# Attention plus mixture-of-experts FFN on eight cores: the first expert, the router and three quarters of FFN 2 in plain fp32, with v, gates and maxima placed anew

## The chip, the cores and the metric

The kernel runs on all 8 NeuronCores of one Trainium2 chip. Each core does the same program on its own 512 tokens, with no exchange between cores. The metric is the device time in microseconds of the slowest core.

## What is computed

The input x is (4, 1024, 128). It is normalised over its last axis, and the result xn feeds an attention block and a mixture-of-experts block; both are added to x. Cut to what matters:

```
xn  = layernorm(x)
# attention, 8 heads of 32, keys and values through a latent of 64
q   = xn @ Wq.T ; lat = xn @ Wkv_down.T ; k = lat @ Wk_up.T ; v = lat @ Wv_up.T
att = softmax(q k^T / sqrt(32)) v @ Wo.T
# experts: E = 8, F = 512; a ninth "expert" is the identity
probs = softmax(xn @ router_w + router_b)         # 9 columns, the best 2 are kept as gates
h   = gelu(xn @ w1[e]) ; y[e] = h @ w2[e]         # every expert is computed for every token
out = x + att + sum_e gates[e] * y[e] + gates[8] * xn
```

## The kernel before

A core holds all 1024 tokens of its batch (for k and v) and owns 512 of them. Everything is kept transposed: features on the 128 partitions, tokens along the free axis. PSUM is one tensor of eight banks of 512 fp32 columns. The order on every engine is written out by hand, and engines meet through semaphores.

**Two ways to multiply.** A product in fp32 is done either plain, as one fp32 matmul (two records in the trace), or split: each operand is cut into a high part (a cast to fp32r) and a low part (the difference), and `split3` issues three fp32r matmuls (low x high, high x high, high x low). The high parts are made by ScalarE, the low parts by VectorE or GpSimd.

**Start.** x, const (Wq, Wo, router) and kvw come in by DMA, then the experts' weights w_f[e] (512 KB each, w1 and w2 together). VectorE takes the moments of x, ScalarE a square root, VectorE a reciprocal; the normalised x is turned by TensorE (`turn_x`) in three pieces (256 and 256 own tokens, 512 others) and split into xhi and xlo. q, the router and `up(0)` follow. The router works with split operands and writes to bank 3.

**FFN stage.** Steps s = 0..35, four per expert (s = 4e + c). Step s does `up(s)` (chunk c of FFN 1 of expert e, into bank 0 or 1), GELU on ScalarE, and `down(s-4)` (a chunk of FFN 2, accumulated over four chunks in bank 2 or 3, `DOWN`). FFN 1 is always split. In FFN 2, chunks 0 and 1 are split (`SPLIT`: the low part of h by GpSimd for chunk 0, by VectorE for chunk 1), chunks 2 and 3 are plain. After the last chunk of expert e, `gate(e)` on VectorE multiplies by the broadcast gate row gbc[e], and GpSimd adds to acc. Units of attention are hung into the steps by the table `AT_STEP`: q, k (two halves), v (two halves), the turned gates, and 16 `max` units. A max unit is four small matmuls (four heads, 128 queries by 512 keys) into banks 4 to 7 and one `reduce_max` over 2048 columns on VectorE; the next one may write these banks only when VectorE has read them (`aux_read`).

**The gates' way.** VectorE picks the two best experts in chains of small operations (`route`, after steps 2, 3 and 4), TensorE turns the gates, VectorE copies them to gatesT, SyncE writes them to DRAM, waits, and reads them back broadcast to 128 partitions in three transfers (`gbc_in`: experts 0-1, 2-4, 5-8). SyncE works its list in order. Ahead of the gates stand the 12 transfers of `stack(qst, ..., 0)`, which wait for q_lo (`aux_read` at `count(("q",))`, that is 1); behind them stand 36 more.

**Attention stage.** For 16 pairs of head group and key chunk: four score matmuls, exps on ScalarE, four value matmuls, and on VectorE the running sum of the exps (`add_up`, 2048 columns, for the denominators). The scores of a chunk are released in three parts (`ST`: heads 0 and 1 in banks 0 and 1, head 2 in bank 4, head 3 in bank 5), so there are three exps per chunk. At the end the denominators are summed by TensorE, turned and inverted on VectorE, and the output is projected.

Of the kernel before, what the change touches and what calls it, by code (L numbers as in the profile page):

```python
# [5 lines left out]
B, T, D = 4, 1024, 128  # L6
# [13 lines left out]
WARM_UPS = (12, 2)  # L20
# [12 lines left out]

UP = (0, 1)
DOWN = (2, 3)
AUX = 4
PAIR = {("q",): 4, ("k", 0): 6, ("k", 1): 4, ("v", 0): 6, ("v", 1): 4}
WKV_BANK = 7
ST = ((0, (0, 1)), (4, (2,)), (5, (3,)))
# [7 lines left out]
SPLIT = {0: "pool", 1: "dve"}  # L47
NSPLIT = len(SPLIT)


def maxima(g):
# [12 lines left out]
AT_STEP[22] = [("turn", 0)]  # L64
# [11 lines left out]
def build(nc, x_d, xT_d, w_d, kvw_d, const_d, out_d):  # L76
    gates_d = nc.dram_tensor("gates_d", (E1 * OT, 128), fp32, kind="Internal").ap()
    ctx = ExitStack()
    with ctx:
# [9 lines left out]
        warm = sb("warm", [128, 4])  # L89
# [17 lines left out]

        with ExitStack() as part:
# [10 lines left out]

            same = x[:, OT:TT, :].rearrange("p t d -> p (t d)")  # L120
# [4 lines left out]
            kvw = sb("kvw", [R, D + 2 * H * HD], at=part)  # L125
# [4 lines left out]
            rw_hi = sb("rw_hi", [D, RWP], f32r, part)  # L130
            rw_lo = sb("rw_lo", [D, RWP], f32r, part)
# [22 lines left out]
        ones_set, eps_set, zeroed, ident_set, rank_set, rw_zeroed = (  # L154
            sem("ones_set"), sem("eps_set"), sem("zeroed"), sem("ident_set"), sem("rank_set"), sem("rw_zeroed"))
        ones_in = sem("ones_in")
        chain = sem("chain")
        var_set, std_set, recip_set, xn_set = sem("var_set"), sem("std_set"), sem("recip_set"), sem("xn_set")
        xn_act, x_turned, xhi_set, xlo_set = sem("xn_act"), sem("x_turned"), sem("xhi_set"), sem("xlo_set")
        wkv_done, wkv_hi_set, wkv_split = sem("wkv_done"), sem("wkv_hi_set"), sem("wkv_split")  # L160
        small_hi_set, rw_split, wq_split = sem("small_hi_set"), sem("rw_split"), sem("wq_split")
# [8 lines left out]
        turn_ready, gatesT_ready = sem("turn_ready"), sem("gatesT_ready")  # L170
# [16 lines left out]
        def sums_upto(i):  # L187

            g, c = divmod(i, KC)
            return LAST_SUMMED[0] * g + max(c, 1)  # L190
# [6 lines left out]

        X_PIECES = ((slice(0, W // 2), DOWN[0], slice(0, W // 2)), (slice(W // 2, W), DOWN[1], slice(0, W // 2)),
# [7 lines left out]
        def _(sp):  # L206
            xv = x_d.rearrange("(t p) d -> p t d", p=128)

# [3 lines left out]
            sp.dma_start(x[:, 0:2, :], xv[:, 0:2, :]).then_inc(x_in[0], 16)  # L212
# [3 lines left out]
            load_expert(1)  # L216
            sp.wait_ge(ones_set, 1)
            sp.dma_start(kst[3 * HD:3 * HD + 1, :, :, :].rearrange("p g h t -> p (g h t)").bitcast(fp32),
                         ones[0:G * HG * T // 128, :]).then_inc(ones_in, 16)
            load_expert(2)  # L220
# [31 lines left out]
        def _(pool):  # L252
# [627 lines left out]
```

## Time and profile before

| | |
|---|---|
| time, median of 2 runs | 137.93 us (137.85 to 138.0) |
| time of the profiled execution | 136.21 us |
| its span on the slowest core (core 2) | 133.9 us |
| spans of the eight cores | 132.2 to 133.9 us |
| TensorE busy | 117.7 us (88%) |
| VectorE busy | 101.1 us (76%) |
| ScalarE busy | 79.7 us (60%) |
| GpSimd busy | 43.8 us (33%) |
| stages in the trace | start to about 18.5, FFN to about 89, attention to about 127, end to 133.9 us |

The profile is one execution, seen on its slowest core, core 2. Busy shares are averages over stages with different limits. All instants below count from the start of the span. The time of the profiled execution lies 2.3 us above its span, since it also holds what lies around the recorded instructions.

### The profile page before, as it was taken

What the parts mean: (1) busy time and instruction counts of PE and PEld (TensorE: products, weight loads), DVE (VectorE), ACT (ScalarE), POOL (GpSimd) and SP (SyncE); (2) the same over time, 40 slices, a digit from 0 to 9 for tenths busy, and PEclk for the clock granted to TensorE, in tenths of its full rate; (3) what the DMA queues carried; (4) which work ended last, traced back from release to release, by engine and by line L of the source; (5) the groups of instructions that cost most, each with busy time, mean ns of one, the idle gap of its engine ahead of it and who ended that gap; (6) DMA issues with size and microseconds to landing.
All of it is one profiled execution on the core that took longest, in us unless ns stands there. A gap on an engine that the chain in (4) does not pass through costs nothing.

```text
span 133.9 us, 1664 instructions; the slowest of 8 cores (132.2 to 133.9 us)
## 1 busy us (share of the span) xinstructions
PE 117.7 (88%) x575; PEld 66.5 (50%) x575; DVE 101.1 (76%) x125; ACT 79.7 (60%) x135; POOL 43.8 (33%) x43
## 2 busy tenths in 40 slices
PE   6994759999888999799789998699999999999572
PEld 6864526896544655556346563353434332443130
DVE  0734917596758969897786969893999989999882
ACT  4323995984282556528355375149999996979200
POOL 2021236161067775894816539316000000000000
PEclk9999856998899999999999999999999999999999
DMA  3999996300079999459700000000000000000002
GB/s 94 187 280 328 339 338 206 96 2 0 6 150 250 375 251 244 110 136 208 167 0 0 0 0 0 0 5 2 0 0 0 0 0 5 0 0 2 0 0 78
DMA packets 5815, 12.92 MB, mean 96 GB/s; under 512 B 1132, under 2 KB 2544, under 8 KB 5680
## 3 DMA queue, kind: packets, MB, share of 16 engines
q1 hardware_dynamic: 5248, 12.29, 33.1%
q10 hardware_dynamic: 560, 0.53, 2.0%
q8 instruction: 4, 0.07, 0.2%
q14 instruction: 3, 0.02, 0.1%
HBM read 7.78 MB, written 0.28 MB: 60 GB/s over the span
## 4 chain that ended last, share of the span: by engine, by line
PE 56%; DVE 24%; DMA 7%; ACT 6%; issue 4%; SPq 1%; DVEq 0%
DVE sums L607 10%; PE psum L194 10%; PE psum L689 9%; DVE halfmax L527 9%; PE psum L196 8%; PE psum L195 8%; PE psum L774 7%; DMA w_f<-w_dram 7%; PE psum L797 6%; PE psum L748 5%; ACT P L413 2%; DVE denT L579 1%; ACT L358 1%; ACT L353 1%; DVE rden L587 1%
## 5 line engine op out<-in xcount | busy, mean ns | idle before, releaser
L527 DVE TENSOR_REDUCE halfmax<-psum 128x4 f32<-128x2048 f32 x16 | 36.7, 2291 | 10.3 <-PE psum L748 10.3
L413 ACT ACTIVATE P<-psum 128x512 f32<-128x512 f32 (+1 forms) x48 | 32.9, 740 | 7.6 <-PE psum L774 6.7
L388 ACT ACTIVATE hf<-psum 128x512 f32<-128x512 f32 x32 | 19.1, 598 | 14.6 <-PE psum L196 14.6
L261 POOL TENSOR_TENSOR w_lo<-w_f,w_hi 128x512 fp32r<-128x512 f32 (+1 forms) x16 | 16.1, 1008 | 32.6 <-ACT w_hi L330 27.1
L607 DVE TENSOR_TENSOR sums<-sums,P 128x2048 f32<-128x2048 f32 x11 | 25.2, 2291 | 1.0
L194 PE MATMUL psum<-xhi,w_lo 128*128 128x512 f32 x32 | 19.0, 595 | 4.2 <-POOL w_lo L261 2.5
L774 PE MATMUL psum<-qst,kst 97*128 97x512 f32 x64 | 20.7, 433 | 0.3 <-ACT P L413 0.3
L774 PEld LDWEIGHTS psum<-qst,kst 97*128 97x128 f32 x64 | 11.0, 188 | 16.0 <-ACT P L413 14.2
L689 PE MATMUL psum<-hf,w_f 128*128 128x512 f32 x32 | 17.4, 632 | 0.0
L797 PE MATMUL psum<-P,v 128*32 128x512 f32 x128 | 17.0, 604 | 0.0
L387 ACT ACTIVATE h_hi<-psum 128x512 fp32r<-128x512 f32 x16 | 9.6, 600 | 11.6 <-PE psum L196 11.6
L277 POOL TENSOR_TENSOR acc<-acc,yg 128x512 f32<-128x512 f32 x8 | 12.6, 1571 | 10.3 <-DVE yg L551 9.9
L196 PE MATMUL psum<-xlo,w_hi 128*128 128x512 f32 x32 | 13.4, 418 | 0.0
L195 PE MATMUL psum<-xhi,w_hi 128*128 128x512 f32 x32 | 13.1, 409 | 0.0
L748 PE MATMUL psum<-k_hi,q_hi 32*128 32x512 f32 x64 | 8.1, 498 | 4.5 <-DVE halfmax L527 4.1
L194 PEld LDWEIGHTS psum<-xhi,w_lo 128*128 128x128 f32 x32 | 6.3, 196 | 9.2 <-ACT hf L388 3.3
L261 POOL TENSOR_TENSOR h_lo<-hf,h_hi 128x512 fp32r<-128x512 f32 x8 | 10.2, 1276 | 0.0
L748 PEld LDWEIGHTS psum<-k_hi,q_hi 32*128 32x128 f32 x64 | 3.1, 182 | 10.8 <-DVE halfmax L527 6.2
L195 PEld LDWEIGHTS psum<-xhi,w_hi 128*128 128x128 f32 x32 | 6.4, 200 | 3.9 <-issue 3.2
L330 ACT CAST w_hi<-w_f 128x512 fp32r<-128x512 f32 x8 | 5.0, 621 | 4.6 <-DMA w_f<-w_dram 4.6
L194 PE MATMUL psum<-h_hi,w_lo 128*128 128x512 f32 x16 | 7.5, 472 | 0.0
L196 PEld LDWEIGHTS psum<-xlo,w_hi 128*128 128x128 f32 x32 | 6.3, 198 | 1.6
(119 smaller groups left out, 147.8 us busy)
## 6 DMA issues: line engine op xcount, KB each, us to landing
w_f<-w_dram SPq DMA_DIRECT2D x8, 512.0 KB, 10.2
kst<-k_hi SPq DMA_DIRECT2D x16, 128.0 KB, 5.9
qst<-q_hi SPq DMA_DIRECT2D x16, 64.0 KB, 2.8
gbc<-gates_d SPq DMA_DIRECT2D x1, 1024.0 KB, 11.5
kst<-k_lo SPq DMA_DIRECT2D x8, 128.0 KB, 5.9
gbc<-gates_d SPq DMA_DIRECT2D x1, 768.0 KB, 8.8
qst<-q_lo SPq DMA_DIRECT2D x8, 64.0 KB, 2.6
gbc<-gates_d SPq DMA_DIRECT2D x1, 512.0 KB, 6.1
```

The source lines that it names most:

```text
L194: nc.tensor.matmul(out, w_lo, m_hi, start=start, stop=False)
L195: nc.tensor.matmul(out, w_hi, m_hi, start=False, stop=False)
L196: return nc.tensor.matmul(out, w_hi, m_lo, start=False, stop=stop)
L261: return nc.gpsimd.tensor_tensor(out, whole, high.bitcast(fp32), ALU.subtract)
L388: nc.scalar.activation(hf[:, e % 2, c, :], src, ACT.Gelu).then_inc(gelu_done, 1)
L413: nc.scalar.activation(P[i % PB][:, heads[0]:heads[0] + n, :], psum[:, bank:bank + n, :], ACT.Exp, scale=SCALE).then_inc(exp_done, 1)
L527: nc.vector.reduce_max(halfmax[:, g, kh, :, qt], psum[:, AUX:AUX + HG, :], AX.X).then_inc(aux_read, 1)
L607: nc.vector.tensor_tensor(sums[:, g], (P[(i - 1) % PB] if c == 1 else sums[:, g])[:, :, :], P[i % PB][:, :, :], ALU.add).then_inc(dve_sums, 1)
L689: last = nc.tensor.matmul(out, w_f[:, e, F + 128 * c:F + 128 * c + 128], hf[:, e % 2, c, :], start=c == 0, stop=c == FC - 1)
L748: last = nc.tensor.matmul(psum[:, AUX + h, :], q_hi[rows, g, 128 * qt:128 * qt + 128], k_hi[rows, g, W * kh:W * kh + W], start=True, stop= ...
L774: last = nc.tensor.matmul(psum[:, bank + j, :], kst[:, g, h, 128 * c:128 * c + 128], qst[:, g, h, :], start=True, stop=True)
L797: last = nc.tensor.matmul(psum[rows, PS_O[g], :], v[:, c, 128 * g + HD * h:128 * g + HD * h + HD], P[i % PB][:, h, :], start=c == 0, stop= ...
```

## The change

The change touches six places:

- **First expert.** Both products of expert 0 are plain fp32, from w_f and a whole copy xf of the turned x, so neither its high nor its low parts are made. Its weights come in two transfers of 256 KB. The two own pieces of x are copied whole to xf by ScalarE; xhi and xlo are then made from xf by VectorE.
- **Router.** Four plain fp32 matmuls from xf, ahead of `up(0)`; the logits go to bank 6. The order is now router, `up(0)`, `up(1)`, q. The inverse deviation is exp(-0.5 ln(var + eps)) on ScalarE, and three table loads stand where four stood.
- **v and gates.** v is made in four units of two token tiles (after steps 7, 11, 15 and 19), each in the DOWN bank that is idle at that place. The unit `("v", g)` with g of 1 to 3 waits for `yg_done >= g`, that is for `gate(g-1)`. The gates are turned in bank 3. `aux_read` counts q, k, k and the 16 maxima only, and the stacking of q on SyncE waits for the second k.
- **Maxima.** They are spread over steps 6 to 33, some of them behind `down` of a step (the half steps in `MAX_STEPS`).
- **FFN 2.** Only chunk 0 of experts 1 to 7 is split; chunks 1, 2 and 3 are plain.
- **Attention.** The exps of a chunk are two of 1024 columns instead of one of 1024 and two of 512 (`ST`); the values of chunk i-2 come behind all scores of chunk i. The last running sum is done in two halves of the columns.

```
-ST = ((0, (0, 1)), (4, (2,)), (5, (3,)))
+ST = ((0, (0, 1)), (4, (2, 3)))
-SPLIT = {0: "pool", 1: "dve"}
+SPLIT = {0: "pool"}
+def split_of(e, c):
+    return SPLIT.get(c) if e else None
-READ = ([("q",), ("k", 0), ("k", 1), ("gates",)] + maxima(0) + maxima(1)[:1] + [("turn", 0)] + maxima(1)[1:]
-        + [("turn", 1)])
+READ = [("q",), ("k", 0), ("k", 1)] + maxima(0) + maxima(1)
-AT_STEP = {0: [("q",)], 1: [("other",)], 3: [("k", 0)], 4: [("k", 1)], 5: [("v", 0)], 6: [("v", 1)], 7: [("gates",)]}
-MAX_STEPS = (7, 9, 10, 12, 14, 16, 17, 19, 21, 23, 24, 26, 28, 30, 31, 33)
+AT_STEP = {2: [("other",)], 3: [("k", 0)], 4: [("k", 1)], 6: [("gates",)], 7: [("v", 0)], 11: [("v", 1)],
+           15: [("v", 2)], 19: [("v", 3)], 23: [("turn", 0)]}
+MAX_STEPS = (6, 8, 9.5, 11.5, 13, 15, 17, 18.5, 20.5, 22.5, 24, 26, 28, 29.5, 31.5, 33)
-FIRST_SCORES = {S + 1: (0,), S + 3: (1, 2)}
+FIRST_SCORES = {S + 1: (0,), S + 3: (1,)}
-ROUTE = {2: "probabilities", 3: "first", 4: "second"}
+ROUTE = {2: "first", 3: "second"}
...
 # SyncE
-            sp.dma_start(kvw[:, :], kvw_d).then_inc(kvw_in, 16)
-            sp.dma_start(x[:, OT:TT, :], xv[:, OT:TT, :]).then_inc(x_in[2], 16)
-            load_expert(0)
+            sp.dma_start(const[:, :], const_d).then_inc(const_in, 16)
+            sp.dma_start(kvw, kvw_d).then_inc(kvw_in, 16)
+            sp.dma_start(w_f[:, 0, 0:F], w_d[0][:, 0:F]).then_inc(w_in[0], 16)
+            sp.dma_start(w_f[:, 0, F:2 * F], w_d[0][:, F:2 * F]).then_inc(w2_first, 16)
             load_expert(1)
...
-            sp.wait_ge(aux_read, count(("q",)))
+            sp.wait_ge(aux_read, count(("k", 1)))
             stack(qst, (q_hi, q_lo), 0, (0, 0, 1))
-            sp.wait_ge(aux_read, count(("gates",)))
+            sp.wait_ge(gatesT_set, 1)
             sp.dma_start(gates_d, gatesT[:, :]).then_inc(gates_out, 16)
...
 # TensorE
             def up(s):
...
+                if e == 0:
+                    nc.tensor.matmul(psum[:, UP[s % 2], :], w_f[:, 0, w], xf[:, :], start=True,
+                                     stop=True).then_inc(up_done, 1)
+                    return
...
                 elif kind == "v":
-                    bank = PAIR["v", g]
-                    wait_read(("k", g))
+                    if g == 0:
+                        pe.wait_ge(gatesT_set, 1)
+                    else:
+                        pe.wait_ge(yg_done, g)
                     w = slice(H * HD, 2 * H * HD)
-                    for t in range(4):
+                    for t in range(2):
...
             for i in range(G * KC):
-                for part in range(NS):
-
-                    if i >= 2 and part == NS - 1:
-                        values(i - 2)
-                    if i:
+                if i:
+                    for part in range(NS):
                         scores(i, part)
+                if i >= 2:
+                    values(i - 2)
...
 # VectorE
-                nc.vector.tensor_tensor(sums[:, g], (P[(i - 1) % PB] if c == 1 else sums[:, g])[:, :, :],
-                                        P[i % PB][:, :, :], ALU.add).then_inc(dve_sums, 1)
+                before = P[(i - 1) % PB] if c == 1 else sums[:, g]
+                for cols in HALF if (g, c) == (G - 1, LAST_SUMMED[G - 1]) else (slice(0, W),):
+                    nc.vector.tensor_tensor(sums[:, g, :, cols], before[:, :, cols], P[i % PB][:, :, cols],
+                                            ALU.add).then_inc(dve_sums, 1)
```

How the order moves, at two places. The first is ScalarE's start, from the copies of the two own pieces of x (256 columns each) on; the cast of the other half of the tokens, `xhi` with 512 columns, ends the second list. hf and h_hi are the GELU of one chunk, w_hi the high part of an expert's w1 (512 columns) or w2. Before:

```order
L324 CAST xhi<-psum 128x256 x2
L330 CAST w_hi<-w_f 128x512
L319 ACTIVATE rstd<-mv,eps 128x4
L352 CAST wkv_hi<-psum 128x512
L353 ACT_TABLE_LOAD
L353 ACTIVATE warm<-ones 128x1
L365 CAST q_hi<-psum 128x1024
L357 ACTIVATE prob<-prob 128x36
L358 ACT_TABLE_LOAD
```

And now, on the same engine and at the same place:

```order
L332 COPY xf<-psum 128x256 x2
L325 ACTIVATE rstd<-mv,eps 128x4
L327 ACTIVATE rstd<-rstd 128x4
L356 ACTIVATE prob<-prob 128x36
L357 ACT_TABLE_LOAD
L387 ACTIVATE hf<-psum 128x512
L338 CAST w_hi<-w_f 128x512
L395 CAST wkv_hi<-psum 128x512
L387 ACTIVATE hf<-psum 128x512
L364 CAST q_hi<-psum 128x1024
L387 ACTIVATE hf<-psum 128x512
L377 CAST xhi<-psum 128x512
```

The router's exp and the last table load now come before the first GELU, and the first cast of weights is that of expert 1 (its w_f[1]), behind that GELU.

The second place is TensorE in steps 10 to 12, between two max units (L748 before, L766 now). wkv_hi and wkv_lo with 256 columns are a v unit, hf,w_f is a plain chunk of FFN 2. Before, steps 10 to 12 read:

```order
L748 MATMUL psum<-k_hi,q_hi 128x512 x4
L689 MATMUL psum<-hf,w_f 128x512
L194 MATMUL psum<-xhi,w_lo 128x512
L195 MATMUL psum<-xhi,w_hi 128x512
L196 MATMUL psum<-xlo,w_hi 128x512
L689 MATMUL psum<-hf,w_f 128x512
L194 MATMUL psum<-xhi,w_lo 128x512
L195 MATMUL psum<-xhi,w_hi 128x512
L196 MATMUL psum<-xlo,w_hi 128x512
L748 MATMUL psum<-k_hi,q_hi 128x512 x4
```

And now, from `up(11)` to the max of step 11.5:

```order
L203 MATMUL psum<-xhi,w_lo 128x512
L204 MATMUL psum<-xhi,w_hi 128x512
L205 MATMUL psum<-xlo,w_hi 128x512
L203 MATMUL psum<-wkv_hi,xlo 128x256
L204 MATMUL psum<-wkv_hi,xhi 128x256
L205 MATMUL psum<-wkv_lo,xhi 128x256
L203 MATMUL psum<-wkv_hi,xlo 128x256
L204 MATMUL psum<-wkv_hi,xhi 128x256
L205 MATMUL psum<-wkv_lo,xhi 128x256
L706 MATMUL psum<-hf,w_f 128x512
L766 MATMUL psum<-k_hi,q_hi 128x512 x4
```

Six matmuls of v, which stood in steps 5 and 6 before, now stand in step 11, behind a wait for the first gated expert.

## Rows read from the trace of the kernel before

**Rows 1.** Busy time by stretch (us; engines with their instruction counts; PEclk is the granted clock)

```profile
11.60:14.10 2.50, 0.02 (x1) 0.00 (x0) 1.08 (x3) 1.95 (x4) 1.26 (x1) 1.00 1.04 320
15.40:22.20 6.80, 5.16 (x14) 3.05 (x13) 3.27 (x5) 6.32 (x13) 3.15 (x3) 0.50 0.90 309
44.30:89.10 44.80, 40.67 (x172) 23.81 (x172) 36.89 (x27) 22.73 (x42) 27.20 (x22) 1.00 0.41 105
```

**Rows 2.** The timeline of ScalarE and VectorE at the start (start us, us)

```profile
14.85 1.00 ACT L365 CAST q_hi<-psum 128x1024 fp32r<-128x1024 f32 x1
...
16.02 1.21 DVE L455 TENSOR_TENSOR q_lo<-psum,q_hi 128x1024 fp32r<-128x1024 f32 x1
...
17.87 0.59 ACT L388 ACTIVATE hf<-psum 128x512 f32<-128x512 f32 x1
18.35 0.62 ACT L330 CAST w_hi<-w_f 128x512 fp32r<-128x512 f32 x1
...
20.77 0.69 DVE L455 TENSOR_TENSOR xlo<-psum,xhi 128x512 fp32r<-128x512 f32 x1 [3.53 <-ACT xhi L324]
```

**Rows 3.** DMA issues: the first expert, the first two, the first gates; us to landing

```profile
w_f<-w_dram SPq DMA_DIRECT2D x1, 512.0 KB, 9.6
...
w_f<-w_dram SPq DMA_DIRECT2D x2, 512.0 KB, 10.1
...
gbc<-gates_d SPq DMA_DIRECT2D x1, 512.0 KB, 6.1
```

**Rows 4.** The timeline of SyncE: stacking of q (12 issues), then the gates

```profile
17.26 1.22 SPq L228 DMA_DIRECT2D qst<-q_hi  x2
...
24.89 0.59 SPq L228 DMA_DIRECT2D qst<-q_lo  x1
33.72 0.39 SPq L234 DMA_DIRECT2D gates_d<-gatesT  x1
35.09 1.30 SPq L238 DMA_DIRECT2D gbc<-gates_d  x3
```

**Rows 5.** VectorE's small operations beside GpSimd's (timeline)

```profile
26.17 1.29 POOL L261 TENSOR_TENSOR w_lo<-w_f,w_hi 128x512 fp32r<-128x512 f32 x1 [3.88 <-ACT w_hi L330]
26.29 1.22 DVE L491 TENSOR_TENSOR key<-key,rank 128x36 f32<-128x36 f32 x1
...
30.60 0.20 DVE L491 TENSOR_TENSOR key<-key,rank 128x36 f32<-128x36 f32 x1
```

**Rows 6.** The chain that ended last, in the FFN stage (start us, us, what)

```profile
38.24 2.30 DVE halfmax L527
...
42.86 0.86 PE psum L689 x2
43.72 0.24 PE psum L194
...
44.42 0.43 PE psum L748 x4
44.85 0.43 PE psum L194
```

**Rows 7.** Who TensorE waited for between 32 and 90 us (us, times, longest)

```profile
PE psum L748 <- DVE halfmax L527: 4.1, 5, 1.1
```

**Rows 8.** The timeline at the start of the attention stage

```profile
89.14 2.47 PE L774 MATMUL psum<-qst,kst 97*128 97x512 f32 x6
```

**Rows 9.** The chain that ended last, in the attention stage

```profile
102.49 1.12 PE psum L774 x4
103.61 1.00 PE psum L797 x8
...
109.95 2.30 DVE sums L607
...
126.84 0.68 PE psum L811 x8
```

More of the change, by code:

```diff
@@ L118, in build @@
             x = sb("x", [128, TT, D], at=part)
-            same = x[:, OT:TT, :].rearrange("p t d -> p (t d)")
+            xf = sb("xf", [D, W], at=part)
             stats = sb("stats", [128, TT, 6], at=part)
@@ L196, in split3 @@
             return nc.tensor.matmul(out, w_hi, m_lo, start=False, stop=stop)
+        own = [x_d[W // 2 * j:W // 2 * j + W // 2].rearrange("(p t) d -> p t d", p=128) for j in range(2)]
         X_PIECES = ((slice(0, W // 2), DOWN[0], slice(0, W // 2)), (slice(W // 2, W), DOWN[1], slice(0, W // 2)),
@@ L390, in gelu @@
                     high_w1(e + 1)
-                if c == 1:
+                if c == 1 and e:
                     high_w2(e)
-            for s in range(S + FC):
-                if 0 < s < S:
+            gelu(0)
+            act.wait_ge(wkv_done, 1)
+            nc.scalar.copy(wkv_hi[:, :], psum[:, WKV_BANK, :]).then_inc(wkv_hi_set, 1)
+            gelu(1)
+            unit("q")
+            for s in range(2, S + FC):
+                if s < S:
                     gelu(s)
-                for u in AT_STEP.get(s, ()):
+                for u in AT_STEP.get(s, []) + AT_STEP.get(s + 0.5, []):
                     unit(*u)
-                if s == 0:
-                    gelu(s)
-            nc.scalar.activation(warm[:, 3:4], ones[:, 0:1], ACT.Exp)
+            nc.scalar.preload_act_table_set("natural_log_exp_and_others")
             for i in range(G * KC):
@@ L552, in gate @@
                                         ALU.mult).then_inc(yg_done, 1)
-            for s in range(S + FC):
+            shift_logits()
+            low_x(0)
+            low_x(1)
+            dve.wait_ge(rstd_set, 2)
+            norm(range(OT, TT))
+            dve.wait_ge(wkv_hi_set, 1)
+            low(wkv_lo[:, :], psum[:, WKV_BANK, :], wkv_hi[:, :]).then_inc(wkv_split, 1)
+            dve.wait_ge(exped, 1)
+            link(nc.vector.reduce_sum(top[:, :], prob[:, :, :], AX.X))
+            link(nc.vector.reciprocal(top[:, :], top[:, :]))
+            link(nc.vector.tensor_tensor(prob[:, :, :], prob[:, :, :], bc, ALU.mult))
+            unit("q")
+            for s in range(2, S + FC):
                 e, c = divmod(s, FC)
-                if s == 0:
-                    shift_logits()
-                    dve.wait_ge(wkv_hi_set, 1)
-                    low(wkv_lo[:, :], psum[:, WKV_BANK, :], wkv_hi[:, :]).then_inc(wkv_split, 1)
                 for u in AT_STEP.get(s, ()):
@@ L567, in _ @@
                     route(ROUTE[s])
+                for u in AT_STEP.get(s + 0.5, ()):
+                    unit(*u)
             gate(E - 1)
@@ L655, in router @@
             def router():
+                pe.wait_ge(const_in, 16)
                 for t in range(OT):
-                    cols = slice(128 * t, 128 * t + 128)
-                    last = split3(psum[:, DOWN[1], RWP * t:RWP * t + RWP], xhi[:, cols], xlo[:, cols], rw_hi[:, :],
-                                  rw_lo[:, :])
+                    pe.wait_ge(xf_set, t // 2 + 1)
+                    last = nc.tensor.matmul(psum[:, LOGITS_BANK, RWP * t:RWP * t + E1], xf[:, 128 * t:128 * t + 128],
+                                            const[:, QW + WOW:QW + WOW + E1], start=True, stop=True)
                 last.then_inc(logits_set, 1)
@@ L776, in scores @@
                 last.then_inc(st_ready, 1)
-            for s in range(S + FC):
-                if 0 < s < S:
+            router()
+            up(0)
+            up(1)
+            unit("q")
+            for s in range(2, S + FC):
+                if s < S:
                     up(s)
@@ L782, in _ @@
                     unit(*u)
-                if s == 0:
-                    up(s)
                 if s >= FC:
                     down(s - FC)
+                for u in AT_STEP.get(s + 0.5, ()):
+                    unit(*u)
                 for part in FIRST_SCORES.get(s, ()):
@@ L829, in _ @@
                 if i == KC + 2:
-                    wait_read(("turn", 1))
+                    pe.wait_ge(maxT_set, 2)
                     denominators(0, KC - 1, PS_D[0][0], slice(0, W), True, True)
```

228 lines of the change are left out of this document (105 added, 123 removed).

## The prediction

> **What bounds the kernel now.** I read the spans of the cores first (132.2 to 133.9 us, one picture), then the chain that ended last, then the waits, then stretches of the timeline, since each stage has a limit of its own.
>
> In the FFN stage the chain is TensorE almost throughout: a plain chunk is 0.86 us, one matmul of a split product 0.23 (so 0.70 for three), a max unit 0.43 plus 0.20 on the matmul behind it [rows 6]. It leaves TensorE only where a max unit must wait for VectorE's 2.30 us reduction; TensorE lost 4.1 us to that in five waits [rows 7]. From 44.3 to 89.1 us TensorE was busy 40.7 of 44.8 us [rows 1]. Counting that stretch by units gives 19 ups, 12 split and 12 plain chunks, 13 maxima, a turn and two scores: 13.3 + 8.4 + 10.3 + 8.5 + 0.8 = 41.3, and with the 4.1 of waits 45.4. My prices are 0.6 us too long over such a stretch, which I take off below.
>
> In the attention stage a chunk takes TensorE 1.12 + 1.00 = 2.12 us [rows 9]. VectorE adds in 2.30; it waits for the exps of chunk 9 until 109.95, and from there to 126.84 it sets the pace [rows 9]. The fence between the stages is the last part of the first scores, recorded at 89.14 [rows 8]; from it to the end of the span are 44.8 us.
>
> **Start.** Before, VectorE finishes the third piece of xlo at 21.46 [rows 2]; k, and with it the whole FFN stage, hangs on it. The diff removes the split of w1[0], the router's split, and two steps of ScalarE before the first GELU. What ScalarE meets next is the cast of w1[1], which now stands behind GELU 0 and ahead of everything else. Expert 0 landed 9.6 us after its issue, and the first two 10.1 on the median, so expert 1 took 10.6 [rows 3]; issued at 3.0, it was there at 13.6. The bytes ahead of it are the same afterwards, so I keep 13.6. Behind it come the cast, wkv, GELU 1, q (1.00), GELU 2 and the third xhi; steps of 512 columns follow each other every 0.48 to 0.5 us though each lasts 0.6 [rows 2]. On VectorE q_lo (1.21) and xlo (0.69) follow q_hi: 13.6 + 2.5 + 1.2 + 0.7 + 0.1 gives X = 18.1. The first GELU itself should end near 12.7 (the router's logits, three small steps of about 0.2, the exp, a table load), 0.9 us ahead of expert 1: that is the cover for the new ln/exp pair and for the later first table. Gain 3.4 us; bounds 2.0 (x of the other tokens or the first half expert late, cover gone) and 4.4 (expert 1 not waited for).
>
> **Where the 3.4 us meet the gates.** The text that decides is small: SyncE now waits for the second k before it stacks q, and the gates stand behind those 12 issues. Before, the stacking ran from 17.26 to 25.48 and was over 8 us before the gates were ready at 33.72 [rows 4]; it cost them nothing. Now, from X: k on TensorE 1.4, k_hi 1.0, k_lo 1.2, the second half of the routing 2.2 and the second k_lo 1.2 follow on VectorE, so the second k is read at X + 7.25. Two issues take 1.22 us and a gap, that is 0.63 each, 12 take 7.6 (before, 8.2 with one long one) [rows 4]. Gates to DRAM until the read back is issued: 35.09 - 33.72 = 1.37 [rows 4]. The first broadcast lands 6.1 us later [rows 3], and the gate product takes 0.7.
>
> One cost is added. A routing operation of 36 columns took 1.22 us while GpSimd split a weight, and 0.20 alone [rows 5]; GpSimd's next split now falls on the second routing. The trace bounds this at 0 and 1.0 per meeting; I take 0.4. The Trainium skill, "SBUF — State Buffer", section "SBUF: two separate sides", makes it an exclusive lock: a VectorE operation with two SBUF inputs blocks fully until GpSimd's operation ends. The long row agrees. By that rule a worst meeting costs the whole of a 1.29 us split, and the sum below would be 0.9 us longer than mine; by the lone row, 0.4 shorter.
>
> So the first gate product ends at 18.1 + 7.25 + 0.4 + 7.6 + 1.37 + 6.1 + 0.75 = 41.6 us. Until now nothing on TensorE asked for it before step 12. Now v unit 1 of step 11 does, and all of TensorE is queued behind it, VectorE's maxima too. TensorE gets there at X plus: two k units and eight ups and one split chunk (39 matmuls, 9.0), half-size v 0.7, six plain chunks 5.2, three maxima 1.95, the turned gates and a wait for the second k 0.7: 17.6, that is at 35.7 us. **It stands still for 5.9 us.**
>
> **The rest of the FFN stage.** From there: three v units 2.1, 19 plain chunks 16.3, 6 split 4.2, 20 ups 14.0, 13 maxima at 0.63 to 0.65 8.45, a turn and two scores 0.8, together 45.9. Two maxima need 0.5 + 2.3 + 0.1 = 2.9 us from start to start. The new spacing gives 2.75 once, 1.35 once (31.5 to 33, only one split chunk between them), else 2.9 to 4.3: waits of 0.15 + 1.55 = 1.7 instead of 4.1. This is where VectorE's eight missing splits and the even spacing pay; the 9 chunks that turned from split to plain cost 9 x 0.16 = 1.4, already in the counts. With the 0.6 of correction the fence would stand at 41.6 + 45.9 + 1.7 - 0.6 = 88.6 us.
>
> **The clock.** Before, TensorE ran dry for 2.5 us from 11.6, and from 15.4 to 22.2 its granted clock was 0.50, the level of 1.2 GHz, while it was busy 5.16 of 6.8 us [rows 1]. A stall of 5.9 us should bring the same fall. If the low level ends as long after running dry as there (10.6 us), 4.7 us of work run at it and 2.3 us are lost; that stretch was prolonged by a second lull of 1.6 us. Bounds: 0 (the clock returns with the work) and 3.4 (all 6.8 us fall on work). I take 1.5. The fence moves to 90.1, against 89.14: 1.0 later.
>
> **Attention.** Two exps of 1024 columns take 2.0 us by the cast of that size [rows 2], as the three did. But the second scores wait for the second exp of the chunk before: the first exp can begin 0.85 us after the chunk's first score, both have ended at 2.8, and the second scores, due at 2.12 + 0.57 = 2.69, slip by 0.13 every other chunk, so 2.19 instead of 2.12. Over the eight chunks to VectorE's ninth and at the start that is 0.8 us. The halved last sum lets the first denominators (0.68, [rows 9]) run beside its second half, and the turn begins 0.6 us sooner. Net +0.2; bounds -0.6 (pace unchanged) and +1.8 (each chunk slips by 0.2).
>
> **Sum.** +1.0 + 0.2 = +1.2 us on the profiled execution: its span 133.9 becomes 135.1, its time 136.2 becomes 137.4. The median of the runs shown, 137.93, lies 1.7 above the profiled time; the same step on it gives 139.1 us, 0.9% more. About 2% is what a measurement of this kernel can tell from no change. Its own range is 137.5 to 140.7.
>
> **Rivals.**
> - *The gates are in time* (they land by 35.7, or the wait lies elsewhere). Then TensorE runs through: 35.7 + 45.9 + 1.7 - 0.6 = 82.7, no fall of the clock, +0.2 in attention: -6.2, 131.7 us. For it: the start is 3.4 us earlier, and the routing needs only 10 small operations. Against it: 12 issues and 6.1 us of landing are rows, not estimates, and each shortens by tenths at most. Half of it (a stall of 2 to 3 us, clock kept) gives -2 to -4. Together 17%.
> - *Slower by over 2%:* the clock. The 6.8 us at 0.50 [rows 1] fall wholly on the work after the stall: 3.4 instead of 1.5, +3.1, 141.0 us. It decides from 6.1 us of low clock on. For it: eight cores, and the slowest counts. Against it: the stall itself uses up part of the low stretch. 18%.
> - *The pairs of exps* are latency-bound: 0.2 per chunk, +1.6 on attention: 140.7 us. For it: TensorE has no slack left in 2.12 [rows 9]. Against it: VectorE is slower than both. 10%.
> - *Only the start changes nothing:* expert 1 lands as before and a late x eats the cover; the gates and the fence are 1.4 later: 140.5 us. 7%.
>
> **How the numbers follow.** My forecast has 48%. From it, the pairs and the late start come most of "same"; the range from 135.4 to 141.5 leaves out most of the first rival and the tail of the second. Faster by over 2% (below 135.2) 0.16, within 2% 0.62, slower 0.22.
>
> **What would show each step.** Right: xlo's third piece done near 18; SyncE's gates_d issue near 33.5, not near 27; a wait of TensorE of some 6 us for VectorE's first yg at 41 to 42, the largest of the trace; a granted clock of 0.50 around it; waits for the maxima below 2.5 us; scores at 89 to 91; chunks 2.1 to 2.3 us apart; the last denominators' turn 0.5 us sooner relative to the last sum. Wrong: TensorE busy from 36 to 41, gates landed before 37, or an attention stage that differs from 44.8 us by more than 2.

## The result: slower by 5.6%

| | before | after |
|---|---|---|
| time, median (range) | 137.09 us (136.15 to 138.04), 10 runs | 145.31 us (143.78 to 153.38), 11 runs |
| time of the profiled execution | 136.21 us | 143.84 us |
| its slowest span | 133.9 us | 141.8 us |
| spans of the eight cores | 132.2 to 133.9 us | 134.1 to 141.8 us |
| VectorE busy | 101.1 us (76%) | 94.6 us (67%) |

The ratio is 1.056 (95% interval 1.051 to 1.062). The range on record ended at 141.5 us. Some executions run long, in part with cores held near a granted clock of 0.81: the ratios leave them out while medians and ranges hold them all, and since every one of the six executions of the kernel with the edits of e1 and e2 below together had such cores (144.97 us), it gives no comparison of times.

These are the spans and the mean granted clocks of three cores. Before, the eight spans lay within 1.7 us of each other; now within 7.7, and in the main the longer span goes with the lower mean clock:

```profile
core 0: 140.4 us, clock 0.934
core 1: 134.1 us, clock 0.970
core 2: 141.8 us, clock 0.928
```

The page of the profile has a row of the granted clock, in tenths, for core 2 in 40 slices of 3.5 us. It says where:

```profile
PEclk9995699986997579999999999959999999999999
```

Four dents: at the start, at 30, at 45 and at 93 us. The stretches view of the same core measures them, columns as in [rows 1]:

```profile
core 2: us, PE busy (x) PEld busy (x) DVE busy (x) ACT busy (x) POOL busy (x), PEclk, DMA share, GB/s
10.00:17.00 7.00, 7.00 (x19) 4.64 (x19) 3.24 (x13) 3.61 (x6) 1.28 (x1) 0.51 1.00 334
30.80:34.20 3.40, 3.40 (x10) 2.19 (x9) 2.01 (x1) 0.60 (x1) 0.00 (x0) 0.52 0.32 81
41.90:46.20 4.30, 0.00 (x0) 0.00 (x0) 0.68 (x1) 0.60 (x1) 0.00 (x0) 0.78 0.83 253
46.30:51.00 4.70, 4.70 (x14) 2.66 (x15) 0.60 (x1) 0.59 (x1) 1.27 (x1) 0.50 1.02 371
51.00:91.00 40.00, 39.36 (x165) 22.70 (x163) 29.45 (x19) 19.61 (x37) 22.21 (x21) 1.00 0.36 86
92.50:95.80 3.30, 3.30 (x9) 1.82 (x7) 3.09 (x3) 0.33 (x1) 0.03 (x1) 0.55 0.00 0
```

TensorE does nothing from 41.9 to 46.2 us, then works at the 1.2 GHz level until 51. After that, from 51 to 91 us, it is busy 39.36 of 40 us. The waits of TensorE between 30 and 98 us name the standstill; beside it the five waits for VectorE's maxima [rows 7] have become one (us in all, times, longest):

```profile
PE psum L203 <- DVE yg L544: 4.4, 1, 4.4
PE psum L766 <- DVE halfmax L521: 1.5, 1, 1.5
```

The timeline of SyncE (first of the 12 issues, last, then the gates), against [rows 4], and VectorE's of the routing and the first gate, against [rows 5]:

```profile
29.93 1.67 SPq L238 DMA_DIRECT2D qst<-q_hi  x2
...
37.34 0.59 SPq L238 DMA_DIRECT2D qst<-q_lo  x1
37.98 0.60 SPq L244 DMA_DIRECT2D gates_d<-gatesT  x1
39.58 1.30 SPq L248 DMA_DIRECT2D gbc<-gates_d  x3
```

```profile
25.22 1.22 DVE L489 TENSOR_TENSOR key<-left,top 128x36 f32<-128x36 f32 x1
...
27.58 1.21 DVE L503 TENSOR_TENSOR gates<-prob,key 128x36 f32<-128x36 f32 x1
28.69 1.21 DVE L449 TENSOR_TENSOR k_lo<-psum,k_hi 128x1024 fp32r<-128x1024 f32 x1
29.82 0.27 DVE L528 COPY gatesT<-psum 36x128 f32<-36x128 f32 x1
...
45.52 0.69 DVE L544 TENSOR_TENSOR yg<-psum,gbc 128x512 f32<-128x512 f32 x1 [3.75 <-DMA gbc<-gates_d]
```

The gates are ready in gatesT at 30.1 us, as the stacking of q begins; they leave at 37.98, behind it. That is the mechanism of the prediction. The start is not. TensorE's timeline on core 2, and then on core 1:

```profile
8.89 1.12 PE L657 MATMUL psum<-yg 64*128 64x512 f32 x2 [1.75 <-DMA yg<-kvw_dram]
9.94 0.63 PE L637 MATMUL psum<-ones 128*128 128x128 f32 x2
10.36 1.72 PE L665 MATMUL psum<-const,xf 128*128 128x9 f32 x8
11.93 3.76 PE L679 MATMUL psum<-xf,w_f 128*128 128x512 f32 x4
14.70 1.84 PE L721 MATMUL psum<-xhi,wq_lo 128*128 128x512 f32 x2
```

```profile
7.09 1.12 PE L657 MATMUL psum<-yg 64*128 64x512 f32 x2
...
8.47 0.96 PE L665 MATMUL psum<-const,xf 128*128 128x9 f32 x8
9.54 1.98 PE L679 MATMUL psum<-xf,w_f 128*128 128x512 f32 x4
10.96 1.02 PE L721 MATMUL psum<-xhi,wq_lo 128*128 128x512 f32 x2
```

The kvw product (L657) waits 1.75 us for its transfer, now third in SyncE's list; behind it the router and `up(0)` run at the low clock (3.76 against 1.98 us for the same four records). On the late cores (0, 2, 4 and 7) that wait is 1.75 to 2.11 us, on the others at most 0.83. q begins at 14.70 on core 2 and 10.96 on core 1, the third piece of xlo ends at 20.70 and 16.62. Over the eight cores its start spreads from 15.9 to 21.9 us (before: 19.7 to 20.8).

### The profile page after: what moved, and what is told of

The parts are those of the page before. It is cut to its first block, busy times and chain, and to the rows that moved or that the text cites. A ratio compares the mean times of both kernels' runs of the same rounds, so it can differ in the third digit from the quotient of the medians.

```text
span 141.8 us, 1584 instructions; the slowest of 8 cores (134.1 to 141.8 us)
## 1 busy us (share of the span) xinstructions
PE 125.6 (89%) x556; PEld 66.6 (47%) x556; DVE 94.6 (67%) x115; ACT 70.4 (50%) x105; POOL 35.2 (25%) x40
## 3 DMA queue, kind: packets, MB, share of 16 engines
q1 hardware_dynamic: 4880, 12.30, 30.1%
## 4 chain that ended last, share of the span: by engine, by line
PE 54%; DVE 21%; DMA 10%; SPq 6%; ACT 5%; issue 2%; DVEq 0%; ACTq 0%
PE psum L706 14%; DVE sums L612 10%; PE psum L788 7%; PE psum L203 7%; SPq L238 5%; PE psum L204 5%; PE psum L205 5%; DMA yg<-kvw_dram 5%; PE psum L815 5%; PE psum L766 4%; DMA gbc<-gates_d 4%; ACT P L415 3%; PE psum L679 3%; DVE k_lo L449 2%; DVE halfmax L521 2%
## 5 line engine op out<-in xcount | busy, mean ns | idle before, releaser
L521 DVE TENSOR_REDUCE halfmax<-psum 128x4 f32<-128x2048 f32 x16 | 36.7, 2293 | 20.3 <-PE psum L766 20.3
L415 ACT ACTIVATE P<-psum 128x1024 f32<-128x1024 f32 x32 | 31.0, 1023 | 12.4 <-PE psum L788 12.4
L387 ACT ACTIVATE hf<-psum 128x512 f32<-128x512 f32 x32 | 19.1, 598 | 23.3 <-PE psum L205 23.1
L706 PE MATMUL psum<-hf,w_f 128*128 128x512 f32 x50 | 28.7, 662 | 0.0
L612 DVE TENSOR_TENSOR sums<-sums,P 128x2048 f32<-128x2048 f32 (+1 forms) x12 | 25.3, 2112 | 1.0
L271 POOL TENSOR_TENSOR w_lo<-w_f,w_hi 128x512 fp32r<-128x512 f32 (+1 forms) x14 | 11.9, 869 | 41.8 <-ACT w_hi L338 39.2
L788 PEld LDWEIGHTS psum<-qst,kst 97*128 97x128 f32 x64 | 10.4, 193 | 17.4 <-ACT P L415 14.6
L287 POOL TENSOR_TENSOR acc<-acc,yg 128x512 f32<-128x512 f32 x8 | 10.2, 1281 | 15.4 <-DVE yg L544 14.9
L205 PE MATMUL psum<-xlo,w_hi 128*128 128x512 f32 x28 | 11.3, 404 | 0.0
L706 PEld LDWEIGHTS psum<-hf,w_f 128*128 128x128 f32 x50 | 9.4, 205 | 3.6 <-issue 2.1
L766 PE MATMUL psum<-k_hi,q_hi 32*128 32x512 f32 x64 | 8.5, 523 | 2.2 <-DVE halfmax L521 1.5
L544 DVE TENSOR_TENSOR yg<-psum,gbc 128x512 f32<-128x512 f32 x8 | 5.5, 684 | 5.3 <-DMA gbc<-gates_d 3.7
L386 ACT ACTIVATE h_hi<-psum 128x512 fp32r<-128x512 f32 x7 | 4.2, 599 | 8.7 <-PE psum L205 8.7
L766 PEld LDWEIGHTS psum<-k_hi,q_hi 32*128 32x128 f32 x64 | 3.2, 187 | 10.9 <-DVE halfmax L521 5.0
L637 PE MATMUL psum<-ones 128*128 128x128 f32 x26 | 6.1, 426 | 1.1 <-DVE ones L430 1.1
## 6 DMA issues: line engine op xcount, KB each, us to landing
kst<-k_hi SPq DMA_DIRECT2D x16, 128.0 KB, 4.5
kst<-k_lo SPq DMA_DIRECT2D x8, 128.0 KB, 5.0
```

Source lines behind the costliest of these rows:

```text
L205: return nc.tensor.matmul(out, w_hi, m_lo, start=False, stop=stop)
L271: return nc.gpsimd.tensor_tensor(out, whole, high.bitcast(fp32), ALU.subtract)
L387: nc.scalar.activation(hf[:, e % 2, c, :], src, ACT.Gelu).then_inc(gelu_done, 1)
L415: nc.scalar.activation(P[i % PB][:, heads[0]:heads[0] + n, :], psum[:, bank:bank + n, :], ACT.Exp, scale=SCALE).then_inc(exp_done, 1)
L521: nc.vector.reduce_max(halfmax[:, g, kh, :, qt], psum[:, AUX:AUX + HG, :], AX.X).then_inc(aux_read, 1)
L612: nc.vector.tensor_tensor(sums[:, g, :, cols], before[:, :, cols], P[i % PB][:, :, cols], ALU.add).then_inc(dve_sums, 1)
```

## The experiments

Each kernel is the changed one plus its edit, unless said otherwise. "X" is the end of the third piece of xlo. Medians of the kernel before, measured again beside each group of kernels, lay at 136.7 to 137.1 us. "us less" is a difference of medians.

### The late gates

**e1_early_stack** gives the stacking of q its old wait:

```
-            sp.wait_ge(aux_read, count(("k", 1)))
+            sp.wait_ge(aux_read, count(("q",)))
             stack(qst, (q_hi, q_lo), 0, (0, 0, 1))
```

> The change with one constant undone: SyncE stacks the first q when q_lo is read, not when the second k is. Theory A (the gates stand in SyncE's list behind 12 late issues, TensorE stands still for them at v unit 1, and its clock falls): the 4.4 us stall of the profiled core and about 2 us of cold clock behind it go, 139 us, gates_d issued as soon as gatesT is set, near 30. Theory B (the late kvw at the start carries the loss): the stall shrinks in the trace but the time stays above 143. Theory C (the paired exps carry it): above 143 too.

Measured: 138.21 us, ratio to before 1.011 (1.005 to 1.017), 7.1 us less than the changed kernel. Its slowest core, SyncE's timeline:

```profile
28.43 0.59 SPq L238 DMA_DIRECT2D qst<-q_lo  x1
31.47 0.38 SPq L244 DMA_DIRECT2D gates_d<-gatesT  x1
```

The stack is done at 29.0 us, 2.4 us before the gates leave. TensorE's wait for the first gated expert shrinks to this:

```profile
PE psum L203 <- DVE yg L544: 0.5, 1, 0.5
```

**e6_gates_first** leaves the stack late, even later, and puts the gates ahead of it:

```
-            sp.wait_ge(aux_read, count(("k", 1)))
-            stack(qst, (q_hi, q_lo), 0, (0, 0, 1))
             sp.wait_ge(gatesT_set, 1)
             sp.dma_start(gates_d, gatesT[:, :]).then_inc(gates_out, 16)
...
+            sp.wait_ge(aux_read, count(("k", 1)))
+            stack(qst, (q_hi, q_lo), 0, (0, 0, 1))
             stack(kst, (k_hi, k_lo), 0, (0, 1, 0))
```

> The changed kernel, but on SyncE the write of the turned gates and their three broadcasts stand ahead of the 12 transfers that stack q; the wait for the second k moves behind them with the stack, so the stack is as late as in the changed kernel, or later. Theory A (the queue: what costs the changed kernel its 7 us is that the gates stand behind 12 issues of 0.63 us on SyncE): the gates go out as soon as they are turned, near 29 to 31 us, the wait of TensorE for the first gated expert is gone, and the time is that of the kernel with the early stack, 138.2 us, within 1 us. Rival B (the later wait itself: q stacked late delays something in the attention stage, or the early stack helped by moving DMA traffic): 143 us or more stays. Rival C (the routing, slowed by GpSimd's lock, is what is late): the stall shrinks by less than half.

Measured: 136.83 us, ratio 1.002 (0.997 to 1.007); the wait for the first gated expert is 0.6 us. So the harm lies in the order of SyncE's queue and not in stacking q late. e6 came 1.4 us below e1, more than the 1 us that I allowed; I leave that open: both spread over the cores as their starts do.

**e11_filled_stall** keeps the late gates, and lets TensorE work while it waits (the products are read by nobody):

```
+                        if g == 1:
+                            wait_read(("max", 0, 1, 0))
+                            for _ in range(13):
+                                nc.tensor.matmul(psum[:, AUX, :], xhi[:, 0:128], xhi[:, 0:W], start=True, stop=True)
                         pe.wait_ge(yg_done, g)
```

> The changed kernel, with 13 matmuls of 512 columns whose result nobody reads (3.0 us of work, into a bank that is free) put on TensorE ahead of v unit 1's wait for the first gated expert. The wait for the gates is as long as before, and nothing else changes. Theory J (of the 7 us that the late gates cost, some 2.4 are the clock: it falls to half in the stall and stays there for up to 5 us of work behind it): the low stretch at 44 to 51 us goes, the first gated expert ends at the same instant on each core, first scores come 2 to 2.5 us sooner after it, and the time falls from 145.3 by 2 to 2.5 us to about 143. Rival K (the clock falls there for another reason, or the standstill is all of the cost): no change, or +0.5 where a core's stall is shorter than 3 us.

Measured: 142.98 us (141.5 to 144.61), ratio 1.042 (1.034 to 1.050), 2.3 less than without. Slowest core, timeline of TensorE and the stretches:

```profile
41.35 3.25 PE L751 MATMUL psum<-xhi 128*128 128x512 f32 x13
46.15 0.38 PE L203 MATMUL psum<-wkv_hi,xlo 128*128 128x256 f32 x1 [1.55 <-DVE yg L544]
```

```profile
41.00:46.00 5.00, 3.60 (x15) 2.36 (x13) 0.89 (x2) 0.60 (x1) 0.00 (x0) 1.00 0.85 180
46.00:51.00 5.00, 4.74 (x25) 2.99 (x25) 2.39 (x2) 2.24 (x5) 1.28 (x1) 1.00 0.99 349
```

The gated expert comes as late as before, at 46.1 us, but TensorE's clock stays at 2.4 GHz: 25 records in the five microseconds behind it instead of 14 in 4.7. From the first gated expert's end to the second part of the first scores it now takes 46.9 us on this core, and 46.8 to 47.2 on every core; in the changed kernel 48.3 to 50.7. The difference between the two is the clock. On cores 2, 3 and 6 of the changed kernel it includes the later low stretch (92.5 us on core 2), which e11 does not fill and which no core of e11 has ahead of its scores.

### The start

**e2_dma_order** brings kvw and the other half of x forward:

```
-            sp.dma_start(const[:, :], const_d).then_inc(const_in, 16)
             sp.dma_start(kvw, kvw_d).then_inc(kvw_in, 16)
+            sp.dma_start(x[:, OT:TT, :], x_d[W:T].rearrange("(p t) d -> p t d", p=128)).then_inc(x_in[2], 16)
...
 # ScalarE
-            act.dma_start(x[:, OT:TT, :], x_d[W:T].rearrange("(p t) d -> p t d", p=128)).then_inc(x_in[2], 16)
+            act.dma_start(const[:, :], const_d).then_inc(const_in, 16)
```

> The change with the first transfers in the order of before: kvw second and the other tokens' x third on SyncE, const second on ScalarE. Theory A: xlo's third piece moves from 20.7 to about 18, but the gates move with it by 2.6 us only, so the stall stays: 142.7 us. Theory B: 138 to 140 us, and all cores start alike (kvw product near 7.3). Theory C: within 1 us of the change.

Measured: 141.7 us, ratio 1.037 (1.028 to 1.046), 3.6 less than the changed kernel. The third piece of xlo starts between 15.9 and 18.2 us on all cores, and TensorE still waits 2.5 to 6.7 us for the first gated expert: theory A, a little better than its 142.7.

**e12_late_kvw_only** moves TensorE's kvw product behind the router instead, and leaves the transfers alone:

```
-            pe.wait_ge(kvw_in, 16)
-            nc.tensor.matmul(psum[:, WKV_BANK, :], kvw[:, 0:D], kvw[:, D:D + 2 * H * HD], start=True,
-                             stop=True).then_inc(wkv_done, 1)
             warm_up(WARM_UPS[1])
...
             router()
+            pe.wait_ge(kvw_in, 16)
+            nc.tensor.matmul(psum[:, WKV_BANK, :], kvw[:, 0:D], kvw[:, D:D + 2 * H * HD], start=True,
+                             stop=True).then_inc(wkv_done, 1)
             up(0)
```

> The changed kernel, and only TensorE's kvw product moved behind the router. It tells the share of the start in the miss while the late gates stay. The third piece of xlo should start before 19.1 us on all cores (20.2 us and 21.9 us on the late ones before), and since the gates hang on it, the whole of it carries on: theory D: 145.3 - 3 = 142.3 us. Rival L: the wait for the gates swallows what the start gains, because their way does not hang on the start: 145 us.

Measured: 142.31 us (140.16 to 149.84), ratio 1.029 (1.021 to 1.036). The median is 3.0 less; the ratio rests on two executions, 140.16 and 141.24, and by it the gain is 3.8. xlo starts at 15.1 to 19.6 us, on two cores later than the 19.1 that I expected. What the start gains is carried to the end, since the gates hang on it: from X to the first gated expert the cores take 23.8 to 25.7 us, as in the changed kernel (23.6 to 26.1).

The move takes away the wait for kvw and not the low clock. On five of its cores the clock falls at the start all the same. On the slowest, core 7, const is late too (1.25 us), and `up(0)` is as slow as on core 2 of the changed kernel:

```profile
8.44 1.06 PE L662 MATMUL psum<-const,xf 128*128 128x9 f32 x8 [1.25 <-DMA const<-consts_dram]
...
11.71 3.78 PE L676 MATMUL psum<-xf,w_f 128*128 128x512 f32 x4
```

In e12 and e7 (below) together, the five cores whose clock holds reach X at 15.8 to 16.9 us, the eleven others at 17.7 to 20.3.

**e7_late_kvw** is the same edit on top of the early stack and the three exps (e5 below, 136.72 us).

> The kernel with the early stack and the exps in three parts (136.7 us), with one more edit: TensorE's product of kvw, first in its list, moves behind the router. Theory D (late start: kvw lands third on SyncE behind const, up to 8.9 us, and TensorE can turn no x before): the turns of x begin 1 to 1.5 us earlier on the late cores, the third piece of xlo starts before 19 us on all of them, the spread of the spans shrinks from 6.8 to under 4 us, and the time falls by 1 to 1.5 us to about 135.4. Rival E (x itself, or const for the router, is as late as kvw on those cores): spans and time stay within 0.5 us, and xlo still starts near 20 to 21 us on the late ones.

Measured: 133.62 us, ratio 0.978 (0.970 to 0.985), 3.1 less than e5, twice the expected gain. The latest xlo starts at 19.05 us instead of 21.65. The spread of the spans shrank, if by less than expected: 126.7 to 132.3 us instead of 128.0 to 134.8. Over all kernels with the product first and kvw third in the queue, the latest core's xlo starts at 20.7 to 21.9 us; with either edit, at 17.4 to 19.6.

### The exps in pairs

**e5_three** is e1 with the exps in three parts and the values ahead of the last scores, as before the change:

```
-ST = ((0, (0, 1)), (4, (2, 3)))
+ST = ((0, (0, 1)), (4, (2,)), (5, (3,)))
...
-FIRST_SCORES = {S + 1: (0,), S + 3: (1,)}
+FIRST_SCORES = {S + 1: (0,), S + 3: (1, 2)}
...
-                if i:
-                    for part in range(NS):
+                for part in range(NS):
+                    if i >= 2 and part == NS - 1:
+                        values(i - 2)
+                    if i:
                         scores(i, part)
-                if i >= 2:
-                    values(i - 2)
```

> The change with the early stacking and, besides, the exps of a chunk in three as before (heads 0 and 1, head 2, head 3, values ahead of the last scores). Theory C puts 1.3 us or more on the pairs: 1.3 us below the first run. My price of 0.8 gives 0.8 below it. If VectorE hides the exps it is the same within 0.3 us.

Measured: 136.72 us, ratio 0.999 (0.993 to 1.005), 1.5 less than e1. **e9_before_pairs** is the opposite, the kernel before with the pairs alone.

> The kernel before, with one part of the change alone: the exps of a chunk as two of 1024 columns, the first scores in two parts, and the values behind all scores of a chunk. The prediction put this at +0.8 us (chunks 2.19 instead of 2.12 us apart up to the ninth). Theory H (the second exp of a chunk ends later than TensorE comes to its banks, at every other chunk 0.25 us; the two kernels with and without it differed by 1.5 us): +1.2 to +1.8 us over the kernel before, about 138.4, chunks 2.24 apart. Rival I (VectorE's sums set this stage; the 1.5 us were the clock's spread between runs): within 0.5 us.

Measured: 138.88 us (137.45 to 140.0), against 136.80 for before; its four executions are too spread for an interval, and the two shorter ones (137.45 and 137.90) lie 0.7 and 1.1 above. Its timeline of TensorE shows the pace:

```profile
94.87 1.20 PE L774 MATMUL psum<-qst,kst 97*128 97x512 f32 x4
96.00 1.06 PE L797 MATMUL psum<-P,v 128*32 128x512 f32 x8
97.00 1.43 PE L774 MATMUL psum<-qst,kst 97*128 97x512 f32 x4
98.36 1.06 PE L797 MATMUL psum<-P,v 128*32 128x512 f32 x8
99.36 1.20 PE L774 MATMUL psum<-qst,kst 97*128 97x512 f32 x4
```

From chunk to chunk 2.13 and 2.36 us in turn, so 2.24, where before each took 2.12 [rows 9]. From the second part of the first scores to the end of core 2's span it takes 45.9 us, against 44.8 before; seven of the eight cores agree (45.9 to 46.0, before 44.8 on all). The pairs cost 1.1 us.

### The splits

**e8_split2** is e5 with chunk 1 of FFN 2 split again in experts 1 to 7:

```
-SPLIT = {0: "pool"}
+SPLIT = {0: "pool", 1: "dve"}
```

> The kernel with the early stack and the exps in three parts (136.7 us), with chunk 1 of FFN 2 split again in experts 1 to 7 (its low part by VectorE), as before the change. By the prices of the trace before (0.86 plain, 0.70 split) TensorE has 7 x 0.16 = 1.1 us less to do, and VectorE 7 x 0.6 = 4.2 us more. Theory F (TensorE sets the pace and the even maxima leave VectorE room): 135.6 to 136.2 us. Rival G (VectorE's low part stands in front of maxima, which TensorE then waits for, as before the change, 4.1 us of waits): the gain is eaten, 136.5 to 138 us.

Measured: 133.33 us, ratio 0.975 (0.970 to 0.981), 3.4 less than e5 (theory F had at most 1.1 less) and three times what seven splits should give. The rest is a side effect, which I read from the traces; no run isolates it. VectorE's timeline on core 0 of e5, and then on core 0 of e8:

```profile
21.82 1.22 DVE L489 TENSOR_TENSOR key<-left,top 128x36 f32<-128x36 f32 x1
...
24.17 1.21 DVE L503 TENSOR_TENSOR gates<-prob,key 128x36 f32<-128x36 f32 x1
```

```profile
25.36 1.22 DVE L489 TENSOR_TENSOR key<-left,top 128x36 f32<-128x36 f32 x1
...
27.52 0.22 DVE L503 TENSOR_TENSOR gates<-prob,key 128x36 f32<-128x36 f32 x1
```

w2's high and low parts are twice as long, GpSimd's operation on it starts 0.6 us later relative to the routing (27.75 us, against 23.62 in e5), and the last routing step is over before it. TensorE no longer stands still for the gates, 1.24 us in e5. Where the clock holds, X to the first gated expert takes 18.9 us in e8 and 20.05 in e5. No core of e8 shows a low clock at 26 to 36 us; in e5 three did, the slowest (134.8 us) among them, and there X to the first gated expert took 1.6 us longer.

**e13_filled_gap** tests that lull directly, on e7: 5 matmuls ahead of the wait for the gates and 2 ahead of the first maximum, read by nobody.

> The kernel with the early stack, three exps and the late kvw product (133.6 us), with 5 matmuls of 512 columns that nobody reads ahead of TensorE's wait for the gates, and 2 ahead of its first maximum. There TensorE stood still for 1.24 and 0.75 us, and on six of eight cores its granted clock was 0.50 for 3.4 us right behind it (27 to 33 us), on none of these in the kernel with two split chunks. Theory M (this small lull, too, costs a low stretch of 3.4 us, worth 1.6 us): the low stretch at 27 to 33 us is gone on all cores, third xlo to first gated expert takes 20.7 us on all instead of 22.3 on six, time about 132.2. Rival N (the low stretch is bound to the start's cold clock, not to the lull): the low stretches and the time stay, 133.6 within 0.5.

The slowest core of e7, where the lull leads to a record of 1.77 us for a plain chunk, and its clock:

```profile
27.98 0.27 PE L755 MATMUL psum<-ident,gates 128*36 128x128 f32 x1 [1.24 <-DVE gates L503]
28.99 0.51 PE L763 MATMUL psum<-k_hi,q_hi 32*128 32x512 f32 x4 [0.74 <-DVE k_lo L449]
29.43 1.77 PE L703 MATMUL psum<-hf,w_f 128*128 128x512 f32 x2
```

```profile
30.00:33.40 3.40, 3.40 (x11) 2.44 (x10) 1.84 (x1) 0.60 (x1) 0.00 (x0) 0.53 0.18 42
```

And the slowest core of e13:

```profile
30.00:33.40 3.40, 3.40 (x19) 2.15 (x18) 1.24 (x2) 2.33 (x5) 0.00 (x0) 1.00 0.60 94
79.00:85.00 6.00, 4.51 (x15) 2.04 (x15) 4.41 (x2) 1.42 (x2) 1.28 (x1) 0.78 0.00 0
```

The low stretch at 27 to 33 us, there on five cores of e7 (I had put six on record), is gone on all eight, and X to the first gated expert takes the same on all. The time is another matter: 134.57 us (132.98 to 145.21), against 133.62 for e7 (132.88 to 134.36), not the 1.4 us less that I expected. So theory M holds for the stretch and its 1.6 us, and fails for the time. Three cores of e13 show a low clock at 79 to 85 us that e7 did not have, behind the last maximum's wait of 1.5 us; on the slowest it costs back what was saved. Whether this is chance or tied to the filling, these runs do not tell.

### All together

**e10_best** has the early stack, three exps, the late kvw product and chunk 1 split.

> The changed kernel with four edits together: q stacked early, exps in three parts, the kvw product behind the router, and chunk 1 of FFN 2 split again in experts 1 to 7. The two last edits gave 3.1 and 3.4 us each over the kernel with the two first (136.7 us). If the start's gain and the split's gain are separate, about 131 us; if both came from fewer stretches of low clock on the slowest core, which only go away once, 132.5 to 133.3 us. I expect 132.3.

Measured: 131.18 us (130.96 to 132.77), ratio 0.963 (0.955 to 0.970): 3.7% faster than the kernel before. I expected 132.3; the 131 that stood for separate gains came out. Three of its cores (0, 2 and 3) show no stretch at half clock until the work of TensorE is over, in the last 1.6 us:

```profile
core 0: 125.3 us, clock 0.998
...
core 2: 125.4 us, clock 1.000
core 3: 125.5 us, clock 0.994
...
core 7: 129.0 us, clock 0.974
```

The parts sum to 7.1 + 1.5 + 3.1 + 3.4 = 15.1 us and together gave 145.31 - 131.18 = 14.1, so they are nearly separate; all are differences of medians, each good to about 1 us.

## Why the prediction was wrong

It forecast +1.2 us for the profiled execution and got +7.6 (+7.9 on the span). The same four intervals on core 2, predicted and measured:

| interval on core 2 | predicted | measured | off |
|---|---|---|---|
| start to X | 18.1 | 20.7 | +2.6 |
| X to the end of the first gated expert | 23.5 | 25.5 | +2.0 |
| from there to the second part of the first scores | 47.0, and 1.5 of clock | 46.21 to 96.64: 50.4 | +1.9 |
| from there to the end | 45.0 | 141.8 - 96.64 = 45.2 | +0.2 |

**The start: the step that failed first.** The prediction let the weights of expert 1, landing at 13.6, set the first steps. They set nothing: on core 1 the cast of w1[1] runs at 12.19 us, on core 2 at 14.84, both straight behind the GELU ahead of it. What sets them is TensorE's list. The diff put kvw behind const on SyncE, its product still stands ahead of the router, and on the late cores it waits 1.75 to 2.11 us; then the clock falls. The wait is shown as a cause by e12 and e7. The fall is not shown to come of it alone: core 6 waited 0.83 us without a fall, and in e12 five cores fell without the product in front. I priced only w_f among the new transfers, and let no low clock into the start, though [rows 1] had 6.8 us of it there. e12, e7 and e2 put this step at 3.0 to 3.8 us. My lower bound for the gain, 2.0 us, covered other late transfers; core 2 gained 0.8 and core 0 lost 1. The rival of a start that gains nothing had 7% and a price of 1.4 us.

On core 1 the step from the cast to X took 4.4 us, as predicted (4.5), and its span of 134.1 is near the 135.1 forecast. That nearness is in part luck: X came 1.5 us sooner than forecast, and the broadcast landed in 4.4 us instead of 6.1, against 1.6 us more for the routing. The forecast lies near the early cores, and the time is that of the latest.

**The gates' way** was right in its mechanism and in its main terms: 12 issues in 8.05 us (7.6 predicted), then 7.5 to the broadcast's landing (7.47). One term was mis-sized: 0.4 us for GpSimd's lock. Two routing operations met it, at 1.22 and 1.21 us instead of 0.20, and one took 0.39: 2.2 us. The Trainium skill, "SBUF — State Buffer", section "SBUF: two separate sides", lets a VectorE operation with two inputs in SBUF wait for all that is left of GpSimd's; the trace agrees, since both long rows stand beside an operation of GpSimd (1.29 and 1.26 us). I had taken a value between that rule and the lone row. The price of the whole, late gates against gates in time, was 139.1 - 131.7 = 7.4 us on record; e1 measured 7.1. That they are so near is in part luck: 7.4 was 5.9 of standstill and 1.5 of clock, and core 2 shows 4.4 and 2.4.

**The standstill** was put at 5.9 us and was 4.4 on core 2 (2.5 to 6.5 over the cores). TensorE came to v unit 1 at X + 21.2, not X + 17.6: it stood 2.0 us for the routing and the second k_lo, where 0.7 was counted, and lost about 1.6 to the clock behind that lull. None of it shows in the end, as the gates set the instant.

**The rest of the FFN stage** was right: 47.0 us predicted, 46.8 to 47.2 with the clock held (e11). One wait of 1.5 us for maxima, 1.7 predicted.

**The clock** was the second step that failed: 1.5 us taken, bounds 0 to 3.4. Behind the standstill core 2 worked 4.8 us at half clock (2.4 us lost; the prediction's own reckoning from the rows had given 2.3), and a further low stretch at 92.5 us, after TensorE's wait for the last maximum, cost 1.65 more. In this interval cores 0, 1, 4, 5 and 7 lost the 1.5 of the forecast, cores 2, 3 and 6 some 3.5 (their interval against e11's). The rival on the clock had 18% and the right size, 3.4 us, though it laid all of it behind the standstill; its 141.0 us is too low because it took the start and the routing as forecast.

**Attention** was 0.2 us off: pairs 0.8 predicted, 1.1 measured (e9); halved last sum -0.6 predicted, about -0.8: e5 and e10, with the halved sum and three exps, take 44.0 us from the second part of the first scores to the end, where before took 44.8.

**Plain chunks** in place of split ones were priced right for TensorE (7 x 0.16 = 1.1 us). What they moved on GpSimd, and so in the routing, was worth twice as much, and stood in no step.

The range failed mostly because it treated one core's timeline with its uncertainties, not the slowest of eight cores whose starts and clocks spread apart; the mis-sized lock (1.8 us) came on top on every core.

## What to carry to other kernels

When a diff reorders the first transfers, walk down the list of the engine that consumes them and ask which product is blocked by each one landing late; a product that nobody needs yet belongs behind those that are needed. A transfer that others wait for should not stand in a queue behind a dozen issues that nobody waits for: 12 small issues were worth 7 us. A tuned kernel on eight cores is priced by its slowest core, and here a lull of TensorE of 1.5 to 2 us was followed on some cores by a low clock that cost about 1.6 us more.

## What was not expected of the hardware

- A lull of 1.24 + 0.75 us was enough for the granted clock to fall to 0.50 for 3.4 us right behind it: on five of eight cores of e7, on none of e13, where the lull was filled to 0.37 us.
- The same wait of 1.5 us before the last maximum was followed by a fall on four cores of the changed kernel, on none of e7 and on three of e13; nothing in these traces says which core it will be.
- The kvw transfer of 160 KB, issued at 1.65 us as the third of SyncE's queue, took 7.2 us on core 2 (the product on core 1 started at 7.09 us without a wait, on core 2 at 8.89), and its landing differed between cores by more than 1.5 us in one execution.
- Filling a standstill with useless matmuls returned 2.3 us although the wait stayed.
